# Layer norm's last step: from VectorE to ScalarE, with new step orders on all engines

### What does this kernel compute?

```python
def _layernorm(x, axis=-1, eps=1e-05):
    m = jnp.mean(x, axis=axis, keepdims=True)
    v = jnp.var(x, axis=axis, keepdims=True)
    return (x - m) / jnp.sqrt(v + eps)
...
    x = x + _L0_attn_a_ref(_layernorm(x, axis=-1), ...)
    x = x + _L0_ffn_ref(_layernorm(x, axis=-1), ...)
    x = x + _L0_attn_b_ref(_layernorm(x, axis=-1), ...)
    x = x + _L0_ffn_ref(_layernorm(x, axis=-1), ...)
```

### Which lines change?

The subtraction and multiplication of each norm leave VectorE. VectorE computes instead, for each token, the offset minus mean times `rstd`, a 128x1 operation. ScalarE then computes `xn` from the rows in one activation, with `rstd` as the scale and the offset as the bias. `rstd` gets a slot for each tile instead of two slots, a semaphore for the offset is added, and the strings of all five engines are spelled anew. Only the first line of three strings is shown here.

```diff
     "tensor": spelled("tensor",
-        "cdcddgdgwhhhhhihhghchjdihjjcjhdgjhkhjijhjhdgjjhkhjhjijjhjhjmgkhnjjmjhjhknhoojihjmhkhjhjhjdjhjhjkgjjhkhjjmijjhj"
...
+        "ccddddgwhhhghhihhhgicjjjdjhhjjhcdghjjhhkihdgjhjjkihhjjhjjhgjhjmmhkknnjhjjmjhoohikhjhjhjhjjhjjdjjhhkgjjjmkihhjjj"
...
     "vector": spelled("vector",
-        "abIaIcbIIdcedfedfaedbhhhhhfhhahchbedhfechdfhhehlhdfhhhlhhmmehnmhhnhlfohmhhhhdhhelphhmhhhhnhhlnhfqopqhrhhhslmhht"
...
+        "abaIbIccIIddeafedfdhhehahfhbbhhhecdhhfehcdhhhehfldfhhhhhlhmmhlnnhhemfohhhhhhdhhlpmehhhhqfhhhnnlophhhhrqhhlshmm"
...
     "scalar": spelled("scalar",
-        "IIcIIcffggwfigcIjifjjcjfgjIjijjfgjjjjijjjjgnjjjIjnfjijjjIjjjjIgjjjjijjjjjnjjjjjnfjgijjjrjjjjsjjjjjIjjjjjniujrI"
...
+        "bcIIbcIIffgfgibbgciIjwfjjjjcgjjjiffIgjjijjjjjgjIIjnnjjjfijjjjjjjjjgjjijjjjjfjjjjjnInIqjjjgjjijjjrjjjjjqjjjjIjjj"
...
-        rstd = sb("rstd", [P, 3, 2])
+        rstd = sb("rstd", [P, 3, TILES])
+        offset = sb("offset", [P, 3, TILES])
...
+            def norm_apply(norm, count, rows, last):
+
+                act.wait_ge(offset_ready[norm], count + 1)
+                if last is not None:
+
+                    wait_filled(act, work_filled, last)
+                nc.scalar.activation(xn[:, norm % 2, count % 2, :], rows, ACT.Identity, bias=offset[:, norm, count:count + 1],
+                                     scale=rstd[:, norm, count:count + 1]).then_inc(xn_ready[norm], 1)
...
-            def norm_apply(norm, count, rows, last):
-                slot = count % 2
+            def norm_offset(norm, count):
 
                 dve.wait_ge(rstd_ready[norm], count + 1)
-                if last is not None:
-
-                    wait_filled(dve, work_filled, last)
-                nc.vector.tensor_scalar(xn[:, norm % 2, slot, :], rows, mv[:, norm, slot, 0:1],
-                                        rstd[:, norm, slot:slot + 1], ALU.subtract, ALU.mult).then_inc(xn_ready[norm], 1)
+                nc.vector.tensor_scalar(offset[:, norm, count:count + 1], mv[:, norm, count % 2, 0:1],
+                                        rstd[:, norm, count:count + 1], -1.0, ALU.mult, ALU.mult).then_inc(offset_ready[norm], 1)
```

More of the change, by code:

```diff
@@ L231 @@
     "tensor": spelled("tensor",
-        "cdcddgdgwhhhhhihhghchjdihjjcjhdgjhkhjijhjhdgjjhkhjhjijjhjhjmgkhnjjmjhjhknhoojihjmhkhjhjhjdjhjhjkgjjhkhjjmijjhj"
-        "hjhkhjnjjhjhkjjnhoojgkijjjhrjhjkhjjhskjmjjhhjjkhjhjjjmkjniujvrJnjjokjojksjjjvjjujkjJjCjjkjjmjCjjDrnkksDmGdnouo"
-        "GvJrdgsvuCJDhghhChdDihhGdghGjhjjhjhjhijjjhhkhhjjjhjgkjjihjmjhkhkhjjhjjhjjhkjjhjjjkijmjjnjkjojjnkjjjojjjkjjjkjj"
-        "rjmjjkknsmonouvrJsvuJ"),
+        "ccddddgwhhhghhihhhgicjjjdjhhjjhcdghjjhhkihdgjhjjkihhjjhjjhgjhjmmhkknnjhjjmjhoohikhjhjhjhjjhjdjjhhkgjjjmkihhjjj"
+        "hjhjjhkkhjjhnjjnjoogjjhkkihjhjjhrkjjhhjjjsjjmhjjjmkkhjjhjnjnjjrkkismoojjjuvjjJujjjvJrkkjjsjjjCCjjjnkkDmdnDoouG"
+        "vJrdsgGvuCJDhghhChdhiDhGdhgjGhjjhihjjhhkhjgjhjhjjjhjjhkijhjjhkkhjjmjjhjjhjhjjjhkkijjjmjnjjkknjjjojjjojjjkkjjjm"
+        "jrjjjkknmsnoouvrJsvuJ"),
     "vector": spelled("vector",
-        "abIaIcbIIdcedfedfaedbhhhhhfhhahchbedhfechdfhhehlhdfhhhlhhmehnmhhnhlfohmhhhhdhhelphhmhhhhnhhlnhfqopqhrhhhslmhht"
-        "hhmnrJnAosltpBqJACBmCDrnEFlsDmEtdFenopqfJrAdsBtefCJADhBhhEChFdeDhEfhFdhehhhhfhhhhhlhmhhhhlhhhmnnlopqrmlnsmntop"
-        "qrJstJ"),
+        "abaIbIccIIddeafedfdhehhahfhbbhhhecdhhfehcdhhhehfldfhhhhhlhmmhlnnhhemfohhhhhhdhhlpmehhhhqfhhhnnlophhhhrqhhlshmm"
+        "hhnnrltstompqJABJArBsCCltnmDEnFDoEpdeqfJrFAsdtBefCJAhBhhDEChFhdeDhEfFhdehhhfhhhhhhhlhhlhmhhhhmlnnopqmlrmnstnop"
+        "qrstJJ"),
     "scalar": spelled("scalar",
-        "IIcIIcffggwfigcIjifjjcjfgjIjijjfgjjjjijjjjgnjjjIjnfjijjjIjjjjIgjjjjijjjjjnjjjjjnfjgijjjrjjjjsjjjjjIjjjjjniujrI"
-        "njjjjsjjIjjjujjjCjjjjjCjjDrnFsDGdFnuGfrdgsfuCDgCFdDifGFdgGjjjjjfijjjjjjjgjjijjIjjjjjIjjjjjjijjjnjjjjnjjjjjjjjj"
-        "jjrjjjnsnursu"),
+        "bcIIbcIIffgfgibbgciIjwfjjjjcgjjjiffIgjjijjjjjgjIIjnnjjjfijjjjjjjjjgjijjjjjfjjjjjnInIqjjjgjjijjjrjjjjjqjjjjIjjj"
+        "jjjjrnnIsijjsujjjujjjqrjjBBsjjjjjjCCnDdnFDGuFqfrdsgBfGuCDgBCFdiDfGFdgGjjifjjIjIgjjjjjjjijjjjjjjjjjjjjjijjjjjjn"
+        "njjjjjjjjjqjjjjrjjjnsnuqrsu"),
     "gpsimd": spelled("gpsimd",
-        "aadeddaedaIdedIdeIIdIpqpqIIAIpqADDdpqAdADdDdIIpqpq"),
+        "aaddddaaeeddIdIeeIdpIIpIIIqqpAqADDdpdAqADdDdIIppqq"),
     "sync": spelled("sync",
-        "HiiHHiiHHiiHiHiJHJHJJiHiiiJJ"),
+        "HHiiiiHHHiiHHHiiHHJJJJiiiiJJ"),
 }
@@ L369, in program @@
         rstd_ready = [sem(f"rstd_ready{k}") for k in range(3)]
+        offset_ready = [sem(f"offset_ready{k}") for k in range(3)]
         xn_ready = [sem(f"xn_ready{k}") for k in range(3)]
@@ L520, in inverse_deviation @@
                 pool.wait_ge(var_ready[norm], count + 1)
-                nc.gpsimd.tensor_tensor(rstd[:, norm, count % 2:count % 2 + 1], veps[:, norm, count % 2:count % 2 + 1], neghalf[:],
+                nc.gpsimd.tensor_tensor(rstd[:, norm, count:count + 1], veps[:, norm, count % 2:count % 2 + 1], neghalf[:],
                                         ALU.pow).then_inc(rstd_ready[norm], 1)
@@ L683, in _ @@
                 kind, *at = step
-                if kind in ("xT", "xP", "cT", "fT"):
+                if kind == "ap1":
+                    t = at[0]
+                    norm_apply(0, t, x_sb[:, t, :], ("xT", t - 2) if t >= 2 else None)
+                elif kind == "ap2":
+                    n = at[0]
+                    norm_apply(1, n, rows_of(n), ("fT", n - 2) if n >= 2 else None)
+                elif kind == "ap3":
+                    t = at[0]
+                    norm_apply(2, t, x_sb[:, t, :], ("xP", t - 2) if t >= 2 else ("xT", t + 2))
+                elif kind in ("xT", "xP", "cT", "fT"):
                     turn_hi(step)
@@ L1176, in _ @@
                     t = at[0]
-                    norm_apply(0, t, x_sb[:, t, :], ("xT", t - 2) if t >= 2 else None)
+                    norm_offset(0, t)
                 elif kind in ("xT", "xP", "cT", "fT"):
@@ L1209, in _ @@
                     n = at[0]
-                    norm_apply(1, n, rows_of(n), ("fT", n - 2) if n >= 2 else None)
+                    norm_offset(1, n)
                 elif kind == "F24":
@@ L1223, in _ @@
                     t = at[0]
-                    norm_apply(2, t, x_sb[:, t, :], ("xP", t - 2) if t >= 2 else ("xT", t + 2))
+                    norm_offset(2, t)
                 elif kind == "KV":
```

### What did one profiled run look like?

How to read it: one execution, slowest core, us unless ns; L and a number is a source line. 1 busy time by engine, 2 the same in 40 slices (tenths; PEclk the granted TensorE clock), 3 DMA queues, 4 the chain that set the end, 5 groups by cost and what they waited for, 6 DMA issues and landing times.

```text
span 241.3 us, 3974 instructions; the slowest of 8 cores (238.7 to 241.3 us)
## 1 busy us (share of the span) xinstructions
PE 224.5 (93%) x1362; PEld 155.5 (64%) x1362; DVE 176.1 (73%) x470; ACT 132.8 (55%) x285; POOL 74.9 (31%) x88
## 2 busy tenths in 40 slices
PE   6199988999999989999999999999899999999994
PEld 4189776747666645765656667887786555656771
DVE  1995988999899899888643764666969999153541
ACT  2232745775865765676643774543459469585110
POOL 2745636464040910220341621334331034002030
PEclk9759999999999999999999999999999999999999
DMA  6893000500201002020011030000002000000011
GB/s 136 241 268 129 3 2 1 179 4 1 92 6 64 0 3 66 1 67 4 1 38 52 1 109 0 3 22 0 24 11 80 4 1 0 4 0 0 0 46 43
DMA packets 7251, 10.31 MB, mean 43 GB/s; under 512 B 2144, under 2 KB 3760, under 8 KB 7232
## 3 DMA queue, kind: packets, MB, share of 16 engines
q1 hardware_dynamic: 7232, 10.06, 13.8%
HBM read 8.91 MB, written 0.52 MB: 39 GB/s over the span
## 4 chain that ended last, share of the span: by engine, by line
PE 72%; DVE 15%; issue 5%; POOL 3%; DMA 1%; ACT 1%; DVEq 0%; POOLq 0%; ACTq 0%
PE ctx_ps L893 12%; PE scores L874 11%; PE work L843 9%; PE work L773 9%; PE work L790 8%; PE work L796 7%; PE work L792 7%; DVE xn L1021 4%; PE scores L879 4%; DVE rowmax L1094 3%; PE scores L900 2%; DVE roped L1048 2%; DVE work L1090 2%; PE work L975 2%; DMA x_sb<-in_x 1%
## 5 line engine op out<-in xcount | busy, mean ns | idle before, releaser
L674 ACT ACTIVATE probs<-scores 128x512 f32<-128x512 f32 (+1 forms) x128 | 67.5, 571 | 33.2 <-PE scores L874 16.9
L874 PE MATMUL scores<-QT,KT 128*128 128x512 f32 (+1 forms) x128 | 48.8, 434 | 0.0
L843 PE MATMUL work<-KT,QT 128*128 128x384 f32 (+11 forms) x144 | 44.0, 387 | 0.3
L1090 DVE CUSTOM_DVE_ANT_0 work<-work,seen_sb 128x288 f32<-128x288 f32 (+7 forms) x64 | 34.8, 603 | 1.7 <-PE work L843 1.7
L843 PEld LDWEIGHTS work<-KT,QT 128*128 128x128 f32 x144 | 25.2, 190 | 14.1 <-issue 7.1
L893 PE MATMUL ctx_ps<-probs,V 128*32 128x512 f32 (+1 forms) x256 | 32.0, 577 | 1.1 <-DVE ctxT L1104 1.1
L874 PEld LDWEIGHTS scores<-QT,KT 128*128 128x128 f32 x128 | 23.4, 190 | 11.3 <-ACT probs L674 7.1
L521 POOL TENSOR_TENSOR rstd<-veps,neghalf 128x1 f32<-128x1 f32 x14 | 8.9, 633 | 47.7 <-DVE veps L1011 47.6
L540 POOL TENSOR_TENSOR rot<-qk,sin_sb 128x160 f32<-128x160 f32 (+1 forms) x24 | 15.3, 656 | 23.3 <-DVE qk L1036 15.2
L790 PE MATMUL work<-w_hi,xT_hi 128*128 128x384 f32 (+1 forms) x64 | 20.9, 343 | 1.3 <-ACT xT_hi L610 0.7
L1094 DVE TENSOR_REDUCE rowmax<-work 128x2 f32<-128x128 f32 (+7 forms) x48 | 19.9, 460 | 1.4 <-PE work L852 1.1
(11 more groups left out here) (115 smaller groups left out, 436.5 us busy)
## 6 DMA issues: line engine op xcount, KB each, us to landing
stage<-in_w SPq DMA_DIRECT2D x6, 384.0 KB, 3.1
stage<-in_wd SPq DMA_DIRECT2D x4, 512.0 KB, 4.5
stage<-in_wf SPq DMA_DIRECT2D x2, 536.0 KB, 4.8
x_sb<-in_x SPq DMA_DIRECT2D x4, 256.0 KB, 5.6
probs<-in_w SPq DMA_DIRECT2D x2, 384.0 KB, 8.8
x_own<-x_sb SPq DMA_DIRECT2D x4, 128.0 KB, 2.5
out_x<-x_own SPq DMA_DIRECT2D x2, 256.0 KB, 2.0
b_sb<-in_b SPq DMA_DIRECT2D x1, 384.0 KB, 9.1
```

The costliest lines, as they stand in the source:

```text
L674: nc.scalar.activation(probs[:, s % RING, lo:hi], scores[:, s % SCORE_BANKS, lo:hi], ACT.Exp).then_inc(exp_done, 1)
L843: ins = nc.tensor.matmul(bank(unit)[:, 0:len(gs) * keys], QT[:, n % QRING, q, j * P:(j + 1) * P], KT[:, layer, gs[0]:gs[-1] + 1, 0:keys], ...
L874: ins = nc.tensor.matmul(scores[:, s % SCORE_BANKS, lo:hi], KT[:, layer, g, i * P:(i + 1) * P], QT[:, n % QRING, g // 2, lo:hi], start=Tru ...
L1090: drained(nc.vector.tensor_tensor_reduce(bank(unit)[:, 0:keys], bank(unit)[:, 0:keys], seen[:, BANK - keys:BANK], 1.0, MASKED, ALU.add, AL ...
```

### How long did it take before?

| what | value |
|---|---|
| median of 3 runs | 243.56 us |
| profiled execution, its own time | 243.49 us |
| its span on the slowest core | 241.3 us |
| spans of the eight cores | 238.7 to 241.3 us |
| TensorE matmul busy | 224.5 us (93%) |
| VectorE busy | 176.1 us (73%) |
| ScalarE busy | 132.8 us (55%) |
| GpSimd busy | 74.9 us (31%) |
| chain that ended last | TensorE 72%, VectorE 15%, issue 5%, GpSimd 3% |
| `xn` on VectorE (L1021), 12 tiles of `x_sb` | 15.6 us, mean 1299 ns |

### What was expected?

TensorE, busy for 93% of the span, was taken as the bound, with gains only where it idles for VectorE or can start sooner. Terms: -3.0 - 1.5 + 0.3 = -4.2 us, so 239.4 us, range 235.5 to 243.0 us.

### Faster or slower?

The kernel now needs 2.9% less time.

The changed kernel takes 236.06 us (median of 4 runs, 235.75 to 236.39). The ratio to the kernel before is 0.9708, with a 95% interval of 0.9679 to 0.9738: 7.1 us less than the 243.2 us that the kernel before took beside it (median of 4 runs). In some executions, whatever the kernel, cores of one die show a lower granted clock and take some 15 to 25 us longer; all times and ratios here leave these out.

The account below looks back on a forecast made before the run.

Parts of the forecast that it names:

- That it gets faster: Whole kernel: 239.4 us; faster by over 0.3% with chance 0.80, within 0.3% 0.08, slower 0.12.
- the largest term of the sum: At the kernel's start: 3.0 us won because TensorE's first transposes come 3.9 us sooner.
- The start: First xn pass, 4.67 us, becomes 0.60 us after a 0.15 us offset; transposes 3.9 us sooner, 3.0 us counted.
- The middle: Stretches from 37.6 and 155 us: of 2.7 us TensorE idle time, a lighter VectorE wins 1.5 us.
- Elsewhere TensorE is nearly full and removing VectorE work changes nothing: Outside the start, the two middle stretches and the tail: no gain from less VectorE work.
- The tail: Last pass on the path: 0.55 us becomes 0.15 + 0.60 us and one more handover, a loss of 0.3 us.
- The pass on ScalarE: Each xn pass takes about 0.60 us on ScalarE, as for the 128x512 pass into xT_hi.
- The other side: ScalarE's fourteen passes delay exponentials, new orders open gaps: 4.2 us lost and 1.5 us more, 245 us; slower chance 0.12.

### Why the direction was right and the sum too small

**The main cause.** The 7.1 us needs both halves of the change. With the new step orders alone and the passes still on VectorE, the kernel took 240.95 us, 2.9 us less than before (ratio 0.9882); with the passes moved to ScalarE and the old orders kept, 243.36 us, no difference (1.0016); with both 236.06 us (0.9708). The orders shorten TensorE's busy time, from 224.3 to 220.0 us as the mean of eight cores, but bring new waits behind the passes. The move takes these out: TensorE's idle time is 16.6 us with the orders alone and 13.8 us with both. Followed step by step, the move is worth 3.8 us of span in the new orders, 2.7 us of it between 30 and 40 us and 1.2 us between 155 and 171 us.

**That it gets faster, 239.4 us in a range of 235.5 to 243.0.** It did, and the time lies in the range, but that is partly luck: 4.2 us was forecast and 7.1 us measured, the largest term of the sum did not come, and most of the gain came from places that had no term.

**The start, 3.0 us from the move: this step failed.** The prediction said that the first pass, 4.67 us on VectorE, would be done in 0.75 us with its offset, that the first transposes would come 3.9 us sooner, and that 3.0 us of this would be kept. The pass did go to 0.81 us, and the first transposes came 3.9 us sooner on the slowest cores, at 6.94 us. (The exact size is luck: pass and offset took 1.02 us, and the first rows landed 0.3 us sooner. On two of the eight cores the pass had taken only 1.58 us before, and there was less to win.) TensorE then stood 4.74 us for the second tile, whose rows land at 10.6 us: both tiles' transposes now precede the first product. Until the first row maximum of the attention scores the changed kernel is 2.1 us ahead (27.3 for 29.4 us, mean of eight cores), but it has then put off a transposition of about 0.8 us. The orders alone reach that point at 26.9 us, so in the new orders the move gives nothing there. The same is seen within that one run: its four cores with a first pass of 4.67 us reach that point at 26.9 us and the four with 1.58 us at 26.8 us. With the old orders the move gained 1.2 us up to 30 us. The prediction named the second tile's place and did not ask when its rows arrive.

**The middle, 1.5 us from a lighter VectorE, from 37.6 to 53.7 and from 155 to 187 us: the mechanism was right, the size and the condition were not.** With the old orders the move gained 0.3 us in the first stretch and 0.2 us in the second. In the new ones it gave 2.7 us between 30 and 40 us and 1.2 us between 155 and 171 us. The largest piece is two passes that hold VectorE for 2.00 us: TensorE waits 1.49 us, and its granted clock is 0.50 for the next 3 us, that is 1.2 GHz, where it is 1.00 in the changed kernel. The price of that clock was in no term. Nor was GpSimd's part: undisturbed, a pass takes 0.54 us, but the second of these two began while GpSimd added a bias and took 1.48 us, and between 155 and 171 us a rope operation (the rotation of queries and keys by position) took 1.52 us in place of 0.41 us because, behind a pass, it started after GpSimd's addition and not before it.

**"Elsewhere TensorE is nearly full and removing VectorE work changes nothing": near enough true for the move with the old orders, which lost 0.6 us between 100 and 120 us, but it was taken as a floor.** All of the sum was sought in idle time. The busy time itself fell by 4.6 us on the slowest core, with the same matmuls. The profile models the ends of matmuls, so a short wait between two of them can look busy; that this is in the fall is argued, not shown. What shows that the busy time is no floor is that TensorE's list alone moved it: with 10 pairs of groups of products with V (eight matmuls each) put next to each other in the kernel before, and nothing else changed, it rose from 224.3 to 227.9 us. The products with V are one part of the fall, 30.0 to 28.8 us from start to start, as the neighbouring groups of eight went from 2 pairs to 12. On the slowest cores the busy time of the score products went from 48.8 to 46.4 us and that of the products for the row maxima from 44.0 to 43.0 us. Why these got shorter stays open: the strings of the engines wait on one another, and one engine's new string was not tried beside the old ones of the others.

**The tail, a loss of 0.3 us: right in kind, too small.** With the move alone the last tile's pass cost 0.5 us more (0.21 + 0.81 us and a handover for 0.55 us). The changed kernel hides this: with the new orders alone the VectorE pass began beside an operation of GpSimd and took 1.48 us there, and the move gained 0.4 us.

**The pass on ScalarE, 0.60 us: mis-sized, it took 0.81 us.** The copy that it was priced from has its scale and bias as constants; this one takes both for each token from memory. The Trainium skill, in "ScalarE: Activation LUTs", section "What ACT_TABLE_LOAD costs", says that each such operand adds about 93 ns to an activation. The traces come near it: 0.21 us for two, in a pass that also reads from SBUF where the copy reads from PSUM.

**The other side, 245 us by an order that opens gaps.** It did not come about here: TensorE waited 0.2 us ahead of the score products and 0.0 us ahead of the products with V. But it is real. In the changed kernel, moving 11 groups of products on TensorE ahead by two score products, with the work of all engines unchanged, gave 249.75 us.

### What carries over to other kernels?

Where each engine runs a fixed list, a lighter engine can be worth nothing until the lists are spelled for it, and new lists can be worth less without it: test the halves alone before a gain is given to one of them. Where two kernels share one engine's list, compare them step by step: that tells where each microsecond comes from. Don't take a pipelined engine's busy time for a floor when the order of its steps changes; compare the same operations from start to start. A short wait ahead of TensorE should be priced with the clock that it may cost, and a VectorE operation by what GpSimd is doing when it starts.

### What did the runs show of the hardware that was not expected?

With the new orders alone a wait of 1.49 us was followed by 3 us at a granted clock of 0.50 on every core, in a stretch that is otherwise at 1.00. The length of the wait alone does not decide it: with 11 groups of products moved ahead, all cores waited 1.84 or 1.85 us at some 93 us, and the clock fell on one of the eight.

How long a VectorE operation takes depends on whether GpSimd is at work when it starts. In the kernel before and with the orders alone, 84 of 224 passes began with no GpSimd operation under way, and took 0.54 to 0.55 us; of the other 140, 32 took at most 0.61 us and 108 took 1.07 to 4.67 us, and every one of these 108 ended 0.28 or 0.29 us after a GpSimd operation did. The first pass took 4.67 us where it ended behind six of GpSimd's clearings in a row, and 1.58 us where it ended behind two. Rope operations with two inputs in SBUF took 0.41 to 0.50 us in the kernel before, the changed kernel and its two halves when no GpSimd operation was under way, even if one began meanwhile. They took as little beside a clearing, and up to 2.2 us behind an addition or a split of a whole tile. On ScalarE all 224 passes of the changed kernel and of the move alone took 0.80 to 0.84 us, though 136 of them ran beside a GpSimd operation. The Trainium skill, in "SBUF — State Buffer", section "Who interferes with whom", says that a VectorE operation with two inputs in SBUF contends with a GpSimd operation that reads there, that some with one input can contend too, and that issue order decides who blocks. The traces agree, by the counts above; no run here took GpSimd's work away.

Eight matmuls with 32-column weights took 1.00 us from their start to the next matmul's, and sixteen in a row 1.86 us.
